# A decoder kernel on one core: the steps of its first phase in another order

## The chip, the core and the metric

The kernel runs on one core of a Trainium2 chip. The metric is device time in microseconds (us) from one launch, as the median of several runs. The engines are TensorE (PE, with its weight loads as PEld), VectorE (DVE), ScalarE (ACT), GpSimd (POOL) and SyncE (SP), which issues most DMAs. Each takes its instructions in the order in which the program holds them.

## The reference, cut to what matters

Two decoder layers over 16 sequences of 256 tokens, width 128; each sub-layer adds its input and is followed by a layer norm.

```
x = _layernorm(x + _L0_attn_ref(x, ...))            # 16 heads of 8, causal
x = _layernorm(x + _L0_xattn_ref(x, ctx_768, ...))  # 8 heads of 16, 64 context rows
x = _layernorm(x + _L0_ffn_ref(x, ...))             # 64 experts, top 6, at most 64 tokens each, plus a shared one
x = _layernorm(x + _L1_attn_ref(x, ...))            # 16 heads of 64, causal
x = _layernorm(x + _L1_xattn_ref(x, ctx_768, ...))
x = _layernorm(x + _L1_ffn_ref(x, ...))             # attention with nested widths
```

The change lies in the first two sub-layers and in the routing of the third: softmax of the gate scores, the six largest for every token, and for each expert the first 64 tokens that chose it.

## The kernel before, in words

There are three phases. **Phase one** does L0 (self-attention), L0X (cross-attention) and the router R for all sequences, phase two the experts, phase three the second layer. Phase one is a loop of eight bodies, unrolled in the program; a body takes two sequences, 0 and 1 (the numbers behind tile names), and the steps of both, with those of their routers, stand in one list. The list is a table of letters, `TURNS1`: A and B take the next step of the attention stream of sequence 0 and 1, C and D the next one of their router streams. `AHEAD1 = (33, 26, 0, 0)` says that the first 33 and 26 steps of A and B already belong to the next pair of sequences, so a body holds the end of one pair and the beginning of the next.

```
for turn in turns.split():
    k = "ABCD".index(turn[0])
    for _ in range(int(turn[1:] or 1)):
        out.append((streams[k][at[k]], 1 if at[k] < aheads[k] else 0))
        at[k] = (at[k] + 1) % len(streams[k])
```

Every engine walks this one list and issues its own part of each step, so the table sets the order on all of them. The steps, with the lines where they work:

- **Q**: projection on PE (L568 for L0, L564 for L0X), copied by ACT (L1028, L1026). **C**: DVE masks the keys for the heads (L1166), ACT casts queries and keys to bf16 (L1053, L1056). **V**: values (L606, L1063).
- **S**: a block of scores on PE (L671, causal mask L665; L648 for L0X), whose row maximum DVE takes (L1218). L0 has six S for a sequence, S0 to S5; L0X has one. **N**: the negated maxima turned on PE (L697) and cast by ACT (L1083); it waits for the last S.
- **T**: transposed scores less the maxima on PE (L786, L791, L774; L759 and L761 for L0X), and the exponential on ACT in two halves (L1095). L0 has four, T0 to T3; L0X one. **P**: probabilities times values on PE (L893; L880), copied by ACT after the last one (L1113).
- **A1**: heads turned on PE (L903), divided by their sums on DVE (L1254, L1256). **A2**: turned back (L912, L1116). **W**: output projection on PE (L947), residual and moments on DVE (L1262, L1131, L1136), the root on POOL. **L**: the norm on DVE (L1150). **XT**: its result turned on PE (L552) and copied by ACT (L1014) for the next projection.
- **K, CK**: context keys of L0X (L577) and their masks on DVE (L1174, L1176).
- Router: **XT** (L552), **R1**: gate scores on PE (L956), their maximum on DVE (L1284, L1287), exponential on ACT (L1120). **RN**: a chain of DVE instructions to the chosen experts (L1300 to L1315). **R2**: the choice turned (L964, L1125). **R3**: ranks on PE (L972) and keys on DVE (L1323 to L1326). **RL0 to RL3**: each two rounds of MAX and MATCH_REPLACE on DVE (L1337, L1341; in the last a copy, L1343), which keep the first tokens of every expert; RL0 waits for R3 of both sequences.

S and T share two PSUM units of two banks each (ring Q). An S takes one of them and gives it back when DVE has its maxima; a T takes both and gives each back when ACT has taken the exponential from it. So what decides when the next S or T of either sequence starts is the reduction or the exponential of the one before.

Of the kernel before, what the change touches and what calls it, by code (L numbers as in the profile page):

```python
# [13 lines left out]
SEQS, T, D = 16, 256, 128  # L14
# [92 lines left out]
def phase3_streams():  # L107
# [5 lines left out]
    return [main(s) for s in AB] + [front(s) for s in AB]  # L113


TURNS1 = ("B3 A2 B2 A2 B A C B A5 B A2 B A2 C B2 A2 B D A C D B3 A B D A B3 C D A2 C B D B D A2 B2 A3 B D A B "
          "A B2 A B A D B A2 B4 A B A B D A B A")
TURNS3 = ("B A B2 A2 B A B A2 B A5 B2 A2 B A2 B A2 B4 A B A5 B2 A2 B3 A B2 A B2 A2 B4 A2 B A3 B2 A2 B2 A B7 A "
          "B A B A C B2 A B2 A B2 A B A2 B A C A B2 A B A2 C B C A B A B A B A3 B A2 B2 D A B A3 B2 D A D A B "
          "A2 B A B D A B4 A B A2 B A B A B2 A B A B2 A B A B2 A4")  # L120
# [105 lines left out]
def decoder_program(nc, inp, out):  # L226
    ctx = ExitStack()
    with ctx:
# [157 lines left out]
        class Sync:  # L386


            def __init__(self, tag):
# [49 lines left out]

        plan = {"p1": interleaved(phase1_streams(), TURNS1, AHEAD1),  # L440
                "p3": interleaved(phase3_streams(), TURNS3, AHEAD3)}
# [1588 lines left out]
```

## Time and profile before

| what | value |
|---|---|
| device time, median of 3 runs | 2020.08 us (2018.52 to 2020.89) |
| span of the profiled execution | 2015.1 us |
| PE busy in the span | 1709.3 us (85%) |
| DVE busy | 1122.6 us (56%) |
| ACT busy | 894.8 us (44%) |
| POOL busy | 230.1 us (11%) |
| chain that ended last, by engine | PE 71%, DVE 13%, ACT 10% |

The page prints for the profiled execution its span, from the first to the last instruction, and no device time of its own; the runs' times lie 3.4 to 5.8 us above that span (launch and end), the median 5.0 us. A busy PE is one that has matmuls in flight, not one at its peak, and the shares are means over phases with different limits. Rounds of phase one are read from one L564 of sequence 1 to the next, the point where a body begins.

### The profile page before, as it was taken

What the parts mean: (1) busy time and instruction counts of PE and PEld (TensorE: products, weight loads), DVE (VectorE), ACT (ScalarE), POOL (GpSimd) and SP (SyncE); (2) the same over time, 40 slices, a digit from 0 to 9 for tenths busy, and PEclk for the clock granted to TensorE, in tenths of its full rate; (3) what the DMA queues carried; (4) which work ended last, traced back from release to release, by engine and by line L of the source; (5) the groups of instructions that cost most, each with busy time, mean ns of one, the idle gap of its engine ahead of it and who ended that gap; (6) DMA issues with size and microseconds to landing.
All of it is one profiled execution on the core that took longest, in us unless ns stands there. A gap on an engine that the chain in (4) does not pass through costs nothing.

```text
span 2015.1 us, 45063 instructions
## 1 busy us (share of the span) xinstructions
PE 1709.3 (85%) x19224; PEld 1111.5 (55%) x19224; DVE 1122.6 (56%) x2308; ACT 894.8 (44%) x1641; POOL 230.1 (11%) x392
## 2 busy tenths in 40 slices
PE   3778787778669599899899889989979989989985
PEld 2444444444468456556556656655745655665663
DVE  5566677766764453663663564465365366366343
ACT  2444445445422244454454454544455445435442
POOL 0000110001136200200100010010010010011000
PEclk9987889878979799899999999989989989999997
DMA  7300000000076500000000010010000000000000
GB/s 276 145 22 26 20 15 22 26 26 5 13 159 87 159 20 4 19 25 3 20 25 2 3 43 3 3 40 5 2 22 22 4 20 25 3 2 7 1 2 6
DMA packets 51303, 66.95 MB, mean 33 GB/s; under 512 B 6599, under 2 KB 41905, under 8 KB 50243
## 3 DMA queue, kind: packets, MB, share of 16 engines
q1 hardware_dynamic: 47971, 60.23, 9.2%
q0 software_dynamic: 2560, 3.46, 1.9%
q8 instruction: 155, 2.54, 0.5%
q10 hardware_dynamic: 576, 0.39, 0.1%
q14 instruction: 41, 0.34, 0.1%
HBM read 41.73 MB, written 24.12 MB: 33 GB/s over the span
## 4 chain that ended last, share of the span: by engine, by line
PE 71%; DVE 13%; ACT 10%; issue 3%; DMA 2%; POOL 1%; SPq 0%; ACTq 0%; DVEq 0%; POOLq 0%; PEldq 0%
PE psum L568 8%; PE psum L940 6%; PE psum L833 6%; PE psum L731 5%; DVE peak L1218 4%; ACT prob L1095 4%; PE psum L581 3%; PE psum L820 3%; PE psum L791 3%; PE psum L593 3%; PE psum L893 3%; PE psum L726 2%; PE psum L630 2%; PE psum L637 2%; DMA xz<-x_res 2%
## 5 line engine op out<-in xcount | busy, mean ns | idle before, releaser
L1095 ACT ACTIVATE prob<-psum 128x1024 f32<-128x1024 f32 (+2 forms) x384 | 339.9, 915 | 280.1 <-PE psum L720 96.8
L1218 DVE TENSOR_REDUCE peak<-psum 128x4 bf16<-128x1024 f32 (+2 forms) x176 | 210.1, 1219 | 57.5 <-PE psum L677 28.1
L1218 DVE TENSOR_REDUCE w_shared<-psum 128x4 bf16<-128x1024 f32 x128 | 155.5, 1227 | 142.3 <-PE psum L637 142.3
L1388 POOL TENSOR_TENSOR rstd<-moments,eps 128x2 f32<-128x2 f32 x80 | 15.6, 195 | 1347.7 <-DVE moments L1136 1347.7
L940 PE MATMUL psum<-w_late,qt 128*128 128x128 f32 x1024 | 140.7, 299 | 0.1
L940 PEld LDWEIGHTS psum<-w_late,qt 128*128 128x128 f32 x1024 | 132.4, 211 | 13.4 <-issue 10.9
L568 PE MATMUL psum<-xt,w_late 128*128 128x256 f32 x512 | 133.1, 404 | 5.6 <-ACT xt L1014 4.7
L731 PE MATMUL psum<-qt,kt 64*128 64x256 f32 x1024 | 131.4, 376 | 0.0
L833 PE MATMUL psum<-prob,v_big 128*64 128x256 f32 x1024 | 124.6, 385 | 0.0
L1201 DVE TENSOR_REDUCE w_shared<-psum 128x8 bf16<-128x512 f32 x64 | 41.3, 688 | 144.2 <-PE psum L644 144.2
L568 PEld LDWEIGHTS psum<-xt,w_late 128*128 128x128 f32 x512 | 93.1, 196 | 37.9 <-issue 12.7
L731 PEld LDWEIGHTS psum<-qt,kt 64*128 64x128 f32 x1024 | 98.6, 189 | 9.8
L791 PE MATMUL psum<-qt,kt 32*128 32x256 f32 (+1 forms) x1536 | 103.6, 392 | 0.0
L893 PE MATMUL psum<-prob,va 128*32 128x256 f32 (+1 forms) x1536 | 95.8, 379 | 2.1 <-ACT prob L1095 1.4
L1247 DVE TENSOR_TENSOR qt<-qt,psum 128x1024 f32<-128x1024 f32 x64 | 75.9, 1217 | 32.6 <-PE psum L920 32.6
L791 PEld LDWEIGHTS psum<-qt,kt 32*128 32x128 f32 x1536 | 86.6, 215 | 6.5
L833 PEld LDWEIGHTS psum<-prob,v_big 128*64 128x64 f32 x1024 | 67.9, 136 | 36.8 <-issue 7.3
L1053 ACT CAST qb<-qt 128x1024 bf16<-128x1024 f32 (+1 forms) x112 | 86.3, 770 | 1.3
L1083 ACT CAST shift_n<-psum 128x256 bf16<-128x256 f32 (+1 forms) x48 | 19.6, 408 | 150.0 <-PE psum L697 149.9
L1102 ACT COPY qt<-psum 128x512 f32<-128x512 f32 x64 | 37.5, 585 | 91.8 <-PE psum L833 91.8
L1038 ACT ACTIVATE kt<-psum,b_qk 128x256 f32<-128x256 f32 x128 | 53.7, 470 | 51.5 <-PE psum L581 51.1
L1023 ACT ACTIVATE qt<-psum,b_qk 128x256 f32<-128x256 f32 x128 | 53.7, 471 | 48.0 <-PE psum L568 47.6
(262 smaller groups left out, 3098.9 us busy)
## 6 DMA issues: line engine op xcount, KB each, us to landing
zd<-kx SPq DMA_DIRECT2D x24, 512.0 KB, 5.6
union<-zd SPq DMA_DIRECT2D x16, 768.0 KB, 4.8
xg<-union SPq DMA_DIRECT2D x16, 192.0 KB, 2.0
w_late<-in_w1T SPq DMA_DIRECT2D x1, 2816.0 KB, 12.7
kt<-in_w2T SPq DMA_DIRECT2D x4, 704.0 KB
union<-in_x SPq DMA_DIRECT2D x16, 128.0 KB, 2.2
union<-in_xT SPq DMA_DIRECT2D x16, 128.0 KB, 2.5
xtd<-x_out SPq DMA_DIRECT2D x16, 128.0 KB, 2.0
```

The costliest lines, as they stand in the source:

```text
L568: last = mm(bank[:, j * 256:(j + 1) * 256], w[:, c * 128:(c + 1) * 128], x, start=True, stop=True)
L581: last = mm(bank[:, j * 256:(j + 1) * 256], w1_qkv[:, c * 128:(c + 1) * 128], xt[s][:, :], start=True, stop=True)
L593: last = mm(bank[:, :], xt[s][:, t * 128:(t + 1) * 128], w1_qkv[:, 2048 + 512 * half:2560 + 512 * half], start=True, stop=True)
L731: last = mm(banks[:, u, j * 256:(j + 1) * 256], kt[s][r, c, ktile * 128:(ktile + 1) * 128], qt[s][r, c, :], start=False, stop=turned, skip ...
L791: last = mm(bank[:, 256 * k:256 * k + 256 - q0], km[a][s][r, g, 128 * k:128 * k + 128], qt[s][r, 0, q0:256], start=False, stop=turned or a ...
L833: last = mm(bank[64 * u:64 * u + 64, j * 256:(j + 1) * 256], v_big[s][:, k, h * 64:(h + 1) * 64], prob[s][:, slot + 2 * k + u, j * 256:(j ...
L893: last = mm(bank[32 * j:32 * j + 32, c + q0:c + 256], lhs, p, start=(g == 0 and k == 0), stop=(k == 1), skip_group_check=True)
L940: last = mm(bank[:, t * 128:(t + 1) * 128], qt[s][:, u, t * 128:(t + 1) * 128], w[:, u, :], start=(u == 0 and t == 0), stop=(u == 7), skip ...
L1053: copy(flat(qb[s][:, c, :]), flat(qt[s][:, c, :])).then_inc(y.q16[s], 1)
L1095: nc.scalar.activation(prob[s][:, slot + 2 * i:slot + 2 * i + 2, 0:n], v.pair(step, i)[:, :, 0:n], ACT.Exp, scale=a.scale).then_inc(v.free ...
L1218: nc.vector.tensor_reduce(dst, src, axis=AX.X, op=ALU.max).then_inc(v.free(step), 1)
L1247: tt(unit, unit, flat(v.pair(step)), ALU.mult).then_inc(v.free(step), 1)
```

## The change

The table `TURNS1` is replaced; nothing else. The streams, their inner order and `AHEAD1` are the same, so the same steps are done by the same instructions, and only their interleaving differs.

```
-TURNS1 = ("B3 A2 B2 A2 B A C B A5 B A2 B A2 C B2 A2 B D A C D B3 A B D A B3 C D A2 C B D B D A2 B2 A3 B D A B "
-          "A B2 A B A D B A2 B4 A B A B D A B A")
+TURNS1 = ("B2 A B A3 B2 A C B A2 B A2 B A2 C A B2 A B A D B C A D B3 C A D C A2 D A B2 A B2 D A D B A D B D A2 "
+          "B A B A B A2 B D B A B2 A2 B2 A B3 A B A B A B A")
```

Three places, word for word.

**VectorE, the score block of sequence 0.** `rec1` and `kt1` are A1 of L0X of sequence 1, `peak0` with L1218 the maxima of S0 to S5 of L0 of sequence 0, `summed1` its neighbour's W, `qt0` with L1284 and L1287 R1 of sequence 0. Before:

```order
L1254 RECIPROCAL rec1<-psum 128x16
L1256 TENSOR_TENSOR kt1<-psum,rec1 128x256
L1218 TENSOR_REDUCE peak0<-psum 128x8
L1218 TENSOR_REDUCE peak0<-psum 128x2x2 x2
L1218 TENSOR_REDUCE peak0<-psum 128x8
L1218 TENSOR_REDUCE peak0<-psum 128x2x2 x2
L1262 TENSOR_TENSOR summed1<-psum,x_res1 128x256
L1131 BN_STATS stats1<-summed1 128x6 x2
L1136 BN_AGGR moments1<-stats1 128x2 x2
L1284 TENSOR_REDUCE qt0<-psum 128x2
L1287 TENSOR_SCALAR qt0<-qt0 128x2
```

After:

```order
L1218 TENSOR_REDUCE peak0<-psum 128x8
L1254 RECIPROCAL rec1<-psum 128x16
L1256 TENSOR_TENSOR kt1<-psum,rec1 128x256
L1218 TENSOR_REDUCE peak0<-psum 128x2x2 x2
L1218 TENSOR_REDUCE peak0<-psum 128x8
L1218 TENSOR_REDUCE peak0<-psum 128x2x2
L1284 TENSOR_REDUCE qt0<-psum 128x2
L1287 TENSOR_SCALAR qt0<-qt0 128x2
L1218 TENSOR_REDUCE peak0<-psum 128x2x2
L1262 TENSOR_TENSOR summed1<-psum,x_res1 128x256
```

A1 now stands behind the first reduction and R1 ahead of the last, where the six reductions stood in one piece.

**VectorE, while sequence 1 does its four T.** `kx` is the table of keys that RL0 to RL3 work on, `kxb0` and `kt0` CK of sequence 0, `summed0` W of L0 of sequence 0. Before, from CK to the L of sequence 0 (L1150); A1 stands just ahead:

```order
L1174 TENSOR_TENSOR kxb0<-kt0,head_mask 128x512
L1176 TENSOR_TENSOR kt0<-kt0,slot_mask 128x128
L1337 MAX kx<-kx 128x8
L1341 MATCH_REPLACE kx<-kx 128x320
L1337 MAX kx<-kx 128x8
L1341 MATCH_REPLACE kx<-kx 128x320
L1262 TENSOR_TENSOR summed0<-psum,x_res0 128x256
L1131 BN_STATS stats0<-summed0 128x6 x2
L1136 BN_AGGR moments0<-stats0 128x2 x2
L1150 TENSOR_SCALAR x_tok0<-summed0,moments0,rstd0 128x128 x2
```

After, from RL2 to the same L; RL1 and ahead of it A1 stand before these rows:

```order
L1337 MAX kx<-kx 128x8
L1341 MATCH_REPLACE kx<-kx 128x320
L1337 MAX kx<-kx 128x8
L1341 MATCH_REPLACE kx<-kx 128x320
L1174 TENSOR_TENSOR kxb0<-kt0,head_mask 128x512
L1176 TENSOR_TENSOR kt0<-kt0,slot_mask 128x128
L1262 TENSOR_TENSOR summed0<-psum,x_res0 128x256
L1131 BN_STATS stats0<-summed0 128x6 x2
L1136 BN_AGGR moments0<-stats0 128x2 x2
L1150 TENSOR_SCALAR x_tok0<-summed0,moments0,rstd0 128x128 x2
```

Between A1 and W stood CK and one RL (RL1); now RL1, RL2 and then CK stand there. One of the two R3 that stood ahead of RL0 has moved up, into the score block of sequence 1, and RL3, which stood behind the L of sequence 1, now follows the L of sequence 0.

**TensorE, from the last T of sequence 1 to the cross scores of sequence 0 (L648).** `prob1` with L893 is P of sequence 1, `x_tok0` with L552 XT of sequence 0. Before:

```order
L774 MATMUL psum<-tri_t,ident_inf 32x2x128 x16
L893 MATMUL psum<-prob1,va1 32x256 x4
L893 MATMUL psum<-prob1,va1 32x128 x4
L552 MATMUL psum<-ident,x_tok0 128x128 x2
L893 MATMUL psum<-prob1,va1 32x256 x4
L893 MATMUL psum<-prob1,va1 32x128 x4
L564 MATMUL psum<-xt0,w_early 128x256
L903 MATMUL psum<-ident,qt1 128x128 x4
L648 MATMUL psum<-kxb0,qb0 128x512 x2
```

After:

```order
L774 MATMUL psum<-tri_t,ident_inf 32x2x128 x16
L552 MATMUL psum<-ident,x_tok0 128x128 x2
L893 MATMUL psum<-prob1,va1 32x256 x4
L893 MATMUL psum<-prob1,va1 32x128 x4
L893 MATMUL psum<-prob1,va1 32x256 x4
L893 MATMUL psum<-prob1,va1 32x128 x4
L564 MATMUL psum<-xt0,w_early 128x256
L903 MATMUL psum<-ident,qt1 128x128 x4
L577 MATMUL psum<-ctx_t1,w_early 128x64
L648 MATMUL psum<-kxb0,qb0 128x512 x2
```

P2 of sequence 1 stood ahead of XT and stands behind it now, so that two P lie between XT and the projection L564.

In the first T steps of sequence 0 the Q of sequence 1 (L568) moves from behind T0 to the place ahead of it, and R1 of sequence 0 (L956) leaves that place. The first two S of sequence 1 now stand between T1 and T2 of sequence 0 and the other four behind T3; before, three stood between T2 and T3 and three behind T3. Q of L0 of sequence 0 moves ahead of N and T of L0X of sequence 1, and RN of sequence 1 behind the second of its S.

## Rows read from the trace of the kernel before

**Rows 1.** Busy time by stretch: length, PE, PEld, DVE, ACT, POOL busy, granted clock, DMA, GB/s.

```profile
148.13:214.85 66.72, 52.74 (x713) 30.57 (x712) 45.42 (x114) 30.08 (x66) 6.45 (x12) 0.85 0.07 21
214.85:277.23 62.38, 49.03 (x713) 29.06 (x712) 45.46 (x114) 30.15 (x66) 6.45 (x12) 0.92 0.07 22
360.70:366.75 6.05, 5.46 (x57) 3.75 (x58) 1.99 (x9) 2.69 (x7) 1.60 (x3) 0.50 0.01 3
```

**Rows 2.** Chain of waits, seven rounds of phase one: shares by line.

```profile
by line: DVE peak L1218 14.7%; ACT prob L1095 9.2%; issue 6.9%; PE psum L791 6.2%; PE psum L893 5.9%; PE psum L568 4.7%; PE psum L671 4.4%; PE psum L665 3.7%; PE psum L880 3.6%; PE psum L903 3.0%; ACT qt L1113 2.8%; PE psum L786 2.7%; PE ps
```

**Rows 3.** Timeline, VectorE, first score block (start, length, engine, line, operation; idle before).

```profile
347.15 0.42 DVE L1262 TENSOR_TENSOR summed<-psum,x_res 128x256 f32<-128x256 f32 x1 [0.17 <-PE psum L947]
...
352.23 0.26 DVE L1254 RECIPROCAL rec<-psum 128x16 f32<-128x16 f32 x1 [0.50 <-PE psum L903]
352.52 0.42 DVE L1256 TENSOR_TENSOR kt<-psum,rec 128x256 f32<-128x256 f32 x1
353.70 6.94 DVE L1218 TENSOR_REDUCE peak<-psum 128x8 bf16<-128x1024 f32 x6 [0.76 <-PE psum L665]
...
365.04 0.29 DVE L1284 TENSOR_REDUCE qt<-psum 128x2 f32<-128x128 f32 x1 [3.15 <-PE psum L956]
365.36 0.17 DVE L1287 TENSOR_SCALAR qt<-qt 128x2 f32<-128x2 f32 x1
```

**Rows 4.** Timeline, TensorE, from N of sequence 0 to its second T.

```profile
360.70 0.51 PE L697 MATMUL psum<-neg_ident,peak 128*32 128x128 bf16 x12 [0.91 <-DVE peak L1218]
361.80 0.51 PE L786 MATMUL psum<-shift_n,sel_h 32*128 32x384 bf16 x4 [0.58 <-ACT shift_n L1083]
...
363.89 1.12 PE L956 MATMUL psum<-w_early,x_out 128*128 128x64 f32 x4
364.80 2.02 PE L568 MATMUL psum<-union,w_qkv 128*128 128x256 f32 x4
366.75 0.51 PE L786 MATMUL psum<-shift_n,sel_h 32*128 32x384 bf16 x4
```

**Rows 5.** Timeline, TensorE, from T of sequence 0 to T of sequence 1.

```profile
238.22 0.34 PE L786 MATMUL psum<-shift_n,sel_h 32*128 32x384 bf16 x4
...
241.23 0.34 PE L786 MATMUL psum<-shift_n,sel_h 32*128 32x384 bf16 x4 [0.60 <-ACT prob L1095]
...
243.53 0.39 PE L671 MATMUL psum<-kb,qb 32*128 32x512 bf16 x2 [0.23 <-ACT prob L1095]
...
248.19 0.33 PE L774 MATMUL psum<-tri_t,ident_inf 32*32 32x256 bf16 x16 [1.40 <-DVE peak L1218]
...
255.82 0.34 PE L786 MATMUL psum<-shift_n,sel_h 32*128 32x384 bf16 x4
```

**Rows 6.** Timeline, VectorE, first and last instruction of one RN.

```profile
368.61 0.16 DVE L1300 RECIPROCAL qt<-qt 128x2 f32<-128x2 f32 x1
...
371.29 0.29 DVE L1315 TENSOR_TENSOR qt<-qt 128x128 bf16<-128x128 f32 x1
```

**Rows 7.** Timeline, VectorE, during the T steps of sequence 1.

```profile
254.99 0.42 DVE L1323 TENSOR_TENSOR kx<-psum,x_in 64x256 f32<-64x256 f32 x1 [0.35 <-PE psum L972]
...
256.09 0.43 DVE L1323 TENSOR_TENSOR kx<-psum,x_in 64x256 f32<-64x256 f32 x1
...
261.43 0.48 DVE L1337 MAX8 kx<-kx 128x8 f32<-128x320 f32 x1
...
264.18 0.42 DVE L1262 TENSOR_TENSOR summed<-psum,x_res 128x256 f32<-128x256 f32 x1 [0.22 <-DVE kx L1341]
...
266.62 0.60 DVE L1150 TENSOR_SCALAR x_tok<-summed,moments,rstd 128x128 f32<-128x128 f32 x2 [1.09 <-POOL rstd L1391]
```

**Rows 8.** Timeline, TensorE, from XT of sequence 0 to its cross scores.

```profile
267.27 0.44 PE L552 MATMUL psum<-ident,x_tok 128*128 128x128 f32 x2 [0.40 <-DVE x_tok L1150]
267.84 0.86 PE L893 MATMUL psum<-prob,va 128*32 128x256 f32 x16
...
270.23 0.61 PE L648 MATMUL psum<-kxb,qb 128*128 128x512 bf16 x2 [0.18 <-ACT qb L1053]
```

## The prediction

> **What bounds the kernel now.** First the busy time by stretch [rows 1]. A round of phase one, one body for two sequences, takes 62.38 to 66.72 us, with PE busy for 49.03 to 52.74, DVE for about 45.4 and ACT for about 30.1: no engine is full, so a round is a chain of waits. Then that chain by line [rows 2]: the row maxima on DVE (L1218, 14.7%) and the exponentials on ACT (L1095, 9.2%) lead it, and the rest is short PE work. Both hand back the two units of ring Q, so the order of S and T, and whatever DVE does between two reductions, sets the pace. I cut the round into four stretches where this can be followed, and look at each for what ends last. Phases two and three keep every instruction and are left at no change.
>
> **Stretch 1, the score block of sequence 0.** The six reductions run without a gap, 6.94 us together, and the first waits 0.76 us for PE [rows 3]. DVE is the bound here. Before, A1 of L0X (0.26 + 0.42, with its start 0.71 us) was done ahead of them, with 0.50 us of waiting before it, and R1 (0.29 + 0.17, from start to end 0.49) behind W, with 3.15 us of waiting before it [rows 3]: both cost nothing, because DVE had nothing else to do. In the new order A1 stands behind the first reduction and R1 ahead of the last. N waits for the last reduction, so both lie on the path: +1.20. What is won is at the beginning: W of L0X waited 0.17 us for PE behind the reduction before it [rows 3]; PE comes to it earlier now, and L, the key mask and the first S follow W: −0.17. Sum **+1.0** a round. Bounds: +0.5, if a reduction now finds less to wait for at its beginning (less than the 0.76), and +1.2 without the gain.
>
> **Stretch 2, from N of sequence 0 to its second T.** In the short stretch in rows 1 the granted clock is 0.50, which is 1.2 GHz. N starts at 360.70, T0 at 361.80, R1 at 363.89, Q at 364.80, T1 at 366.75 [rows 4]: 6.05 us, PE-bound behind T0 (2.09 for T0, 0.91 for R1, 1.95 for Q). Now Q stands between N and T0, and R1 is gone from here. T0 then follows N after N's own length, about 0.4, and Q's 1.95: 2.4 instead of 1.10. From T0 to T1 the exponentials count instead of Q and R1: at the full clock one T follows the next after 3.01 us [rows 5], and T0 at half pace is 0.9 us longer, so 3.9 instead of 4.95. Together 6.3 for 6.05: **+0.25**. Bounds: at the full clock T0 comes 0.55 later (Q is then about as long as the wait for the cast that it fills, 0.58 [rows 4], and as much again) and T1 3.01 behind it in both orders, so +0.55; below, 0.
>
> **Stretch 3, from the second T of sequence 0 to the first T of sequence 1.** Before, at full pace: T1 at 238.22, T2 3.01 later, S0 of sequence 1 after 2.30 more (half of the exponentials), T3 4.66 behind that (three reductions), T0 of sequence 1 7.63 behind T3 (S, three more reductions, N, the cast): 17.60 [rows 5]. Now two S stand behind T1, then T2, T3, and four S. One reduction is 6.94 / 6 = 1.16. So T1 to S0 2.30; S0 to T2 4.66 − 1.16 = 3.50; T3 to the next T0 7.63 + 1.16 = 8.79. T2 to T3 has a new wait: PE's R2 of sequence 1 stands ahead of T3, RN of sequence 1 is on DVE behind the second reduction, and an RN takes 2.97 us [rows 6]. T2 starts when that reduction ends, so R2 can go 3.0 us behind it, and T3 some 0.3 later: 3.3. Queued behind R2 on PE are T3 and the four S. Sum 17.89: **+0.3**. Bounds −0.3 (RN is hidden, and N no longer waits for the two P that stood ahead of it) and +0.6.
>
> **Stretch 4, from T0 of sequence 1 to the cross scores of sequence 0.** Before, XT waits 0.40 us for L and stands 11.45 us behind T0 [rows 5, 8]; L comes 2.44 behind W on DVE, and W itself waits 0.22 for RL1 [rows 7]. So DVE's list between the last S and W sets XT. Out of it goes one R3 (256.09 − 254.99 = 1.10) and the wait of 0.35 ahead of it [rows 7]; in comes RL2, as long as RL1 (261.43 to 264.18, 2.75 with the 0.22: I take 2.6). W, L and XT come 1.15 later. PE waits for it: the P2 that stood ahead of XT (0.86 us, rows 8) stands behind it, so XT's wait grows from 0.40 to about 2.4. Then P2 also lies between XT and the projection: XT to the cross scores was 2.96 us with one P in between [rows 8]; a second adds 0.86, less about 0.15, because the cast that the scores waited 0.18 for is no longer last. **+1.85**. RL3, out of the rest of the round, frees DVE only where it waits for PE. Bounds +1.1 (the second P is hidden by the copies) and +2.4 (each RL can stall between its rounds; RL2 as long as RL1 with all its waits, and no gain at the scores).
>
> **The sum.** 1.0 + 0.25 + 0.3 + 1.85 = 3.4 us a round. Stretches 1, 3 and 4 need the router, which the first, partial body lacks, so they count in seven bodies; the last holds only the end of a pair, where R1 ahead of W adds about 0.3, and stretch 2 also counts in the first, 0.25. So 7 × 3.4 + 0.5 = 24 us, on a span of 2015.1: 2039. What lies around the span, 5.0 us to the median of 2020.08, is unchanged, so the time is **2044 us**. With all bounds: 1.3 to 4.75 a round, 2029 to 2054.
>
> **Rivals.**
> *TensorE's clock rises (the other side).* Two rounds with the same work, one at a mean granted clock of 0.85 and one at 0.92, differ by 4.34 us [rows 1]: 62 us for each unit of clock. The clock is at half around the score block and the T behind it, where PE has waited for reductions; A1 and R1 put PE work between the S there. If the half-clock stretches vanished, from the mean of about 0.885, a round would win up to 7 us; I take 5, because PE also waits at the full clock. Less the 3.4 that is 1.6 a round, 11 us: 2009. It decides from a mean clock of 0.885 + 3.4 / 62 = 0.94. Against it: stretch 4 adds two microseconds in which PE does nothing, and stretch 1 gets longer by as much as PE gets to do there.
> The Trainium skill, "TensorE: Matmul & The Clock Gate", Part 1, says that the slow clock is the default and that activity lifts it. By that rule stretch 1 speaks for this rival and stretch 4 against it; the stretch at 0.50 in rows 1, which follows a wait of 0.91 for a reduction, agrees with it, and no row shows where it would tip.
> *The later W is hidden.* If XT finds other work ahead of it, or the cross scores wait for something else, stretch 4 costs nothing: 1.55 a round, 11 us, 2031. For it: K and V of the context are free to be done there. Against: they stand behind XT in PE's list, and PE can't pass it.
> *Both insertions are hidden.* If also A1 and R1 fall into gaps of DVE, only stretches 2 and 3 are left, 0.55 a round: 2024, or 2020 with stretch 3 at its lower bound. For it: at half pace PE delivers the S more slowly. Against: 6.94 us for six reductions is no gap at all.
> That the steps are not moved is excluded by the order of the instructions.
>
> **Chances and range.** The forecast 0.68, the clock 0.12, the hidden W 0.12, both hidden 0.08. About 0.2% (4 us) is what a measurement of this kernel can tell from no change. Faster is the clock, 0.12; the same is both hidden, 0.08; slower are the forecast and the hidden W, 0.80. A clock that moves the other way by 0.01 would add 0.6 us a round, 4 us. The range runs from 2018, which takes in all but the clock, to 2058, the upper bound with such a loss.
>
> **What would show it.** Right, if in the new trace the six reductions of sequence 0 span about 8.1 us with L1254, L1256 and L1284 among them; if T1 stands 6 us or a little more behind N; if T0 to T0 stays near 20.6 to 21 at full pace; if PE's L552 of x_tok waits some 2 us for L1150 behind the last T of sequence 1; and if rounds of about 68 us show a clock of about 0.88. Wrong, if rounds stay at 62 to 67 us: then L552's wait tells whether stretch 4 was hidden, and the granted clock whether the rival has it.

## The result

The new order took 2045.78 us (median of 4 runs, 2043.05 to 2046.96) beside 2019.3 us for the kernel before in the same session (4 runs, 2011.79 to 2020.89). The ratio is 1.0135, with a 95% interval of 1.012 to 1.015: slower, by some 26 us. The profiled execution lasted 2043.05 us with a span of 2041.2, 26.1 us more than before.

The page of the new kernel: its span, the busy time of the engines, the granted clock in 40 slices, and the chain that ended last by engine.

```profile
span 2041.2 us, 45067 instructions
...
PE 1733.6 (85%) x19216; PEld 1118.9 (55%) x19224; DVE 1122.8 (55%) x2308; ACT 895.5 (44%) x1641; POOL 229.8 (11%) x392
...
PEclk9888788797859889999999989989989989999997
...
PE 69%; DVE 14%; ACT 8%; issue 4%; DMA 2%; POOL 2%; SPq 0%; ACTq 0%; DVEq 0%; POOLq 0%; PEldq 0%
```

DVE and ACT are busy for as long as before, to within 1 us. PE is busy 24.3 us longer with the same matmuls. The mean granted clock of the span fell from 0.929 to 0.913.

The busy time by stretch, as in [rows 1]: the longest and the shortest round.

```profile
84.33:155.11 70.78, 56.09 (x711) 31.66 (x711) 45.64 (x113) 30.20 (x66) 6.46 (x12) 0.81 0.06 20
...
426.51:492.65 66.14, 51.65 (x711) 29.14 (x711) 45.10 (x113) 30.09 (x66) 6.47 (x12) 0.87 0.07 21
```

The first of the seven rounds starts at 84.33 us (84.29 before), the last ends at 561.02 (536.71 before). So 24.3 of the 26.1 us lie in the seven rounds. Behind them, the last, partial body adds 2.5 us (from its L564 to the first matmul of phase two, L1550: 37.16 us, 34.66 before), and phases two and three take 0.7 less.

To see where in a round they lie, I cut each round where PE starts a known step and took the mean over the seven. *A* is the round's start (L564 of sequence 1), *S* the first score block step of sequence 0 (L671), *N* its L697, *T0* and *T1* its first two T (L786), *t* the first T of sequence 1, *X* XT of sequence 0 (L552), *C* the cross scores (L648). All in us; rows for the experiments come below.

| | A–S | S–N | N–T0 | T0–T1 | T1–t | t–X | X–C | C–A | round |
|---|---|---|---|---|---|---|---|---|---|
| before, mean | 9.68 | 8.06 | 1.10 | 4.83 | 19.35 | 11.45 | 2.98 | 7.19 | 64.63 |
| after, mean | 9.13 | 10.55 | 2.31 | 3.31 | 18.95 | 12.82 | 4.20 | 6.82 | 68.10 |
| before, at full clock | 9.31 | 7.80 | – | – | 17.60 | 11.45 | 2.96 | 7.00 | |
| after, at full clock | 9.02 | 9.19 | 1.46 | 3.00 | 17.45 | 12.65 | 3.63 | 6.77 | |

The lower two lines are typical lengths (each within 0.05 us of the mean) of those stretches whose granted clock was 0.94 to 1.00. In the kernel before, N to T1 was never at the full clock. A round grew by 3.47 us, against 3.4 in the prediction.

**The score block, S to N.** VectorE in the one round in which it ran at the full clock. `peak` is the maximum of an S, `rec` and `kt` A1, `qt` R1. Columns as in [rows 3].

```profile
436.94 1.22 DVE L1218 TENSOR_REDUCE peak<-psum 128x8 bf16<-128x1024 f32 x1 [2.59 <-PE psum L665]
438.08 0.25 DVE L1254 RECIPROCAL rec<-psum 128x16 f32<-128x16 f32 x1
...
438.71 4.60 DVE L1218 TENSOR_REDUCE peak<-psum 128x4 bf16<-128x1024 f32 x4
443.23 0.28 DVE L1284 TENSOR_REDUCE qt<-psum 128x2 f32<-128x128 f32 x1
...
443.62 1.22 DVE L1218 TENSOR_REDUCE peak<-psum 128x4 bf16<-128x1024 f32 x1
```

A1 and R1 stand among the reductions, nothing waits behind the first one, and the six reach from 436.94 to 444.84: 7.9 us instead of 6.94 [rows 3]. In five of the seven rounds the block looked otherwise. TensorE in the block of the fourth round:

```profile
300.55 0.61 PE L671 MATMUL psum<-kb,qb 32*128 32x512 bf16 x2 [0.80 <-issue]
...
302.66 1.06 PE L903 MATMUL psum<-ident,qt 128*128 128x128 f32 x4
...
308.06 1.12 PE L956 MATMUL psum<-w_early,x_out 128*128 128x64 f32 x4
...
311.41 0.51 PE L697 MATMUL psum<-neg_ident,peak 128*32 128x128 bf16 x12 [0.20 <-DVE peak L1218]
```

From 300.55 on no matmul waits, up to the 0.20 us ahead of N: PE itself is the bound, at half pace. Busy time by stretch, first this block, then the block at the full clock, and then N to T1 in two rounds:

```profile
300.55:311.41 10.86, 10.60 (x79) 5.09 (x79) 8.27 (x11) 2.17 (x9) 0.00 (x0) 0.50 0.08 24
435.70:444.89 9.19, 6.73 (x80) 3.43 (x78) 7.88 (x11) 2.10 (x9) 0.00 (x0) 0.94 0.10 30
...
378.25:384.42 6.17, 4.79 (x54) 3.10 (x55) 4.21 (x14) 2.72 (x6) 1.60 (x3) 0.68 0.01 3
444.89:449.35 4.46, 3.07 (x54) 1.99 (x55) 3.11 (x9) 2.72 (x6) 1.60 (x3) 1.00 0.00 0
```

At 0.50, which is 1.2 GHz, PE is busy for 10.60 of 10.86 us with the same work that takes 6.73 us at 0.94. So the block takes 10.86 us, where it took 9.19 with VectorE as its bound. In the kernel before, PE was busy for 5.52 us of a block at the full clock: A1 and R1 are the work that has come in.

**N to T1.** TensorE, as in [rows 4]:

```profile
378.25 0.51 PE L697 MATMUL psum<-neg_ident,peak 128*32 128x128 bf16 x12 [0.23 <-DVE peak L1218]
378.69 2.08 PE L568 MATMUL psum<-union,w_qkv 128*128 128x256 f32 x4
380.69 0.51 PE L786 MATMUL psum<-shift_n,sel_h 32*128 32x384 bf16 x4
...
384.42 0.34 PE L786 MATMUL psum<-shift_n,sel_h 32*128 32x384 bf16 x4 [1.38 <-ACT prob L1095]
```

Q stands between N and T0 (2.44 us), and T1 waits for ACT, no longer for PE work.

**T1 to t.** TensorE in the fourth round, at the full clock, as in [rows 5]; L964 is R2 of sequence 1:

```profile
316.88 0.34 PE L786 MATMUL psum<-shift_n,sel_h 32*128 32x384 bf16 x4 [1.38 <-ACT prob L1095]
...
319.19 0.39 PE L671 MATMUL psum<-kb,qb 32*128 32x512 bf16 x2 [0.46 <-ACT prob L1095]
...
322.55 0.34 PE L786 MATMUL psum<-shift_n,sel_h 32*128 32x384 bf16 x4 [0.20 <-DVE peak L1218]
...
325.35 0.30 PE L964 MATMUL psum<-ident_b,qt 128*64 128x128 bf16 x2 [0.75 <-DVE qt L1315]
325.58 0.34 PE L786 MATMUL psum<-shift_n,sel_h 32*128 32x384 bf16 x4
...
334.32 0.34 PE L786 MATMUL psum<-shift_n,sel_h 32*128 32x384 bf16 x4
```

R2 waits 0.75 us for RN, and T3 comes behind it, 3.03 us behind T2. (In an S or a T the mask stands first or last, according to the step ahead of it in the list: this T3 begins with L786, the one in rows 5 with L774.) The whole is 17.44 us against 17.60 [rows 5].

**t to the cross scores.** VectorE, as in [rows 7] (RL1 and RL2 without a gap, then CK, then W), and TensorE, as in [rows 8]:

```profile
337.73 0.48 DVE L1337 MAX8 kx<-kx 128x8 f32<-128x320 f32 x1
...
343.08 0.69 DVE L1174 TENSOR_TENSOR kxb<-kt,head_mask 128x512 bf16<-128x512 f32 x1
...
343.89 0.42 DVE L1262 TENSOR_TENSOR summed<-psum,x_res 128x256 f32<-128x256 f32 x1
...
346.32 0.60 DVE L1150 TENSOR_SCALAR x_tok<-summed,moments,rstd 128x128 f32<-128x128 f32 x2 [1.10 <-POOL rstd L1391]
```

```profile
346.98 0.44 PE L552 MATMUL psum<-ident,x_tok 128*128 128x128 f32 x2 [2.38 <-DVE x_tok L1150]
347.34 2.12 PE L893 MATMUL psum<-prob,va 128*32 128x256 f32 x32
...
351.79 0.38 PE L648 MATMUL psum<-kxb,qb 128*128 128x512 bf16 x1
```

The two RL take 5.35 us, 2.67 each. W follows CK at once, so VectorE's list is the bound, and XT waits 2.38 us for its norm (0.40 before, rows 8). Behind that wait PE is slow: P2 and P3, which take 0.86 each at full pace [rows 8], take 2.12 together, and the way to the cross scores is 4.81 us. Busy time of two such stretches, X to C, at the full clock and behind a fall of it:

```profile
482.25:485.88 3.63, 3.39 (x42) 2.22 (x44) 1.95 (x6) 2.59 (x7) 0.73 (x1) 1.00 0.00 0
210.54:215.39 4.85, 4.76 (x42) 3.19 (x44) 1.83 (x6) 1.79 (x5) 0.72 (x1) 0.65 0.00 0
```

### The profile page after: what moved, and what is told of

The parts are those of the page before. It is cut to its first block, busy times and chain, and to the rows that moved or that the text cites. A ratio compares the mean times of both kernels' runs of the same rounds, so it can differ in the third digit from the quotient of the medians.

```text
span 2041.2 us, 45067 instructions
## 1 busy us (share of the span) xinstructions
PE 1733.6 (85%) x19216; PEld 1118.9 (55%) x19224; DVE 1122.8 (55%) x2308; ACT 895.5 (44%) x1641; POOL 229.8 (11%) x392
## 3 DMA queue, kind: packets, MB, share of 16 engines
q0 software_dynamic: 2560, 3.46, 1.9%
## 4 chain that ended last, share of the span: by engine, by line
PE 69%; DVE 14%; ACT 8%; issue 4%; DMA 2%; POOL 2%; SPq 0%; ACTq 0%; DVEq 0%; POOLq 0%; PEldq 0%
PE psum L568 7%; PE psum L940 6%; PE psum L833 6%; PE psum L731 5%; DVE peak L1218 4%; PE psum L581 3%; PE psum L820 3%; ACT prob L1095 3%; PE psum L593 3%; PE psum L893 3%; PE psum L791 3%; PE psum L726 2%; PE psum L630 2%; PE psum L637 2%; PE psum L671 2%
## 5 line engine op out<-in xcount | busy, mean ns | idle before, releaser
L1218 DVE TENSOR_REDUCE peak<-psum 128x4 bf16<-128x1024 f32 (+2 forms) x176 | 210.2, 1218 | 101.7 <-PE psum L665 37.6
L1218 DVE TENSOR_REDUCE w_shared<-psum 128x4 bf16<-128x1024 f32 x128 | 155.5, 1227 | 142.2 <-PE psum L637 142.2
L568 PE MATMUL psum<-xt,w_late 128*128 128x256 f32 x512 | 133.0, 404 | 5.6 <-ACT xt L1014 4.7
L568 PEld LDWEIGHTS psum<-xt,w_late 128*128 128x128 f32 x512 | 93.0, 195 | 37.9 <-issue 12.7
L893 PE MATMUL psum<-prob,va 128*32 128x256 f32 (+1 forms) x1536 | 99.0, 389 | 0.6 <-ACT prob L1095 0.6
```

The costliest lines, as they stand in the source:

```text
L568: last = mm(bank[:, j * 256:(j + 1) * 256], w[:, c * 128:(c + 1) * 128], x, start=True, stop=True)
L893: last = mm(bank[32 * j:32 * j + 32, c + q0:c + 256], lhs, p, start=(g == 0 and k == 0), stop=(k == 1), skip_group_check=True)
L1218: nc.vector.tensor_reduce(dst, src, axis=AX.X, op=ALU.max).then_inc(v.free(step), 1)
```

## The experiments

The theory: each move costs what the prediction says of it, and the part of a stretch that is longer than that is the clock. The rival: the moves themselves cost something else, or one of them (the wait it opens) is what brings the clock down. The edits are shown in the list of steps that the table unrolls to (step, layer, sequence); in the kernels whose list is edited all line numbers are lower by one. Means over seven rounds, in us, from the one profiled execution of each; times (medians) and ratios from the runs. The kernel before was run again beside each group of experiments, with medians from 2017.9 to 2021.7 us, so kernels are compared by their ratios.

| | A–S | S–N | N–T0 | T0–T1 | T1–t | t–X | X–C | C–A | round | half clock | time | ratio to before |
|---|---|---|---|---|---|---|---|---|---|---|---|---|
| before | 9.68 | 8.06 | 1.10 | 4.83 | 19.35 | 11.45 | 2.98 | 7.19 | 64.63 | 14.3 | | |
| after | 9.13 | 10.55 | 2.31 | 3.31 | 18.95 | 12.82 | 4.20 | 6.82 | 68.10 | 23.0 | 2045.8 | 1.0135 (1.012–1.015) |
| before + RL places | 9.85 | 8.18 | 1.09 | 4.74 | 19.14 | 14.07 | 3.50 | 6.98 | 67.56 | 18.6 | 2042.4 | 1.0104 (1.0075–1.0134) |
| before + P2 behind XT | 9.87 | 8.20 | 1.10 | 4.82 | 19.93 | 11.43 | 3.63 | 6.77 | 65.74 | 18.1 | 2027.2 | 1.0026 (1.0013–1.0039) |
| after, RL, A1, P2 back | 9.95 | 9.53 | 2.17 | 3.61 | 19.94 | 13.72 | 3.60 | 6.95 | 69.45 | 28.5 | 2060.1 | 1.0198 (1.0179–1.0217) |
| after, A1 and R1 back | 9.82 | 8.58 | 2.45 | 3.84 | 19.96 | 12.47 | 3.86 | 6.80 | 67.78 | 21.7 | 2042.3 | 1.0100 (1.0081–1.0119) |
| after, P back | 9.76 | 10.75 | 2.42 | 3.28 | 18.25 | 12.81 | 4.00 | 7.04 | 68.31 | 21.2 | 2048.9 | 1.0152 (1.0125–1.0179) |
| after, R1 back | 9.07 | 9.95 | 2.45 | 3.53 | 19.79 | 12.95 | 4.25 | 7.07 | 69.07 | 23.5 | 2049.6 | 1.0138 (1.0107–1.0170) |
| after, Q back | 9.09 | 10.12 | 1.05 | 4.24 | 20.88 | 12.46 | 4.16 | 7.07 | 69.06 | 23.0 | 2047.9 | 1.0139 (1.0111–1.0167) |
| before, R1 behind N | 9.32 | 8.02 | 1.49 | 3.96 | 19.28 | 11.45 | 2.98 | 7.35 | 63.86 | 13.8 | 2015.9 | 0.9983 (0.9967–0.9999) |
| after, RL2 and RL3 back | 9.82 | 10.18 | 2.45 | 3.80 | 19.15 | 12.00 | 3.63 | 6.77 | 67.80 | 22.3 | 2041.8 | 1.0107 (1.0090–1.0124) |
| after, P2 back | 9.03 | 10.44 | 2.45 | 3.66 | 18.60 | 12.67 | 3.37 | 6.80 | 67.02 | 21.1 | 2039.4 | 1.0091 (1.0074–1.0108) |
| after + spare work | 9.11 | 9.12 | 2.44 | 3.70 | 19.43 | 12.99 | 3.82 | 7.07 | 67.68 | 17.5 | 2036.8 | 1.0074 (1.0057–1.0092) |
| before + spare work | 9.64 | 7.87 | 1.10 | 4.94 | 19.73 | 11.37 | 3.26 | 7.02 | 64.93 | 10.8 | 2026.2 | 1.0031 (1.0009–1.0054) |

"Half clock" is how long PE ran at 1.2 GHz in a round, on the mean: for every stretch twice its length times what its mean granted clock lacks to 1, as the clock has these two levels, and summed. The clock is printed to two digits, so the sum is good to about 0.4 us.

**The kernel before, with the RL where the new order has them.**

```diff
 A10 L0 0
+RL1 R 1
 K0 L0X 0
...
 P0 L0 1
+RL2 R 1
 CK0 L0X 0
...
-RL1 R 1
 W0 L0 0
 P1 L0 1
 L0 L0 0
+RL3 R 1
 T30 L0 1
...
-RL2 R 1
 A10 L0 1
...
-RL3 R 1
 P0 L0X 0
```

> The kernel before, with RL1, RL2 and RL3 alone moved to where the new order has them (RL1 behind A1 of sequence 0, RL2 ahead of CK, RL3 behind L of sequence 0). If W is set by VectorE's list: an RL of 2.6 us more lies between the last S and W, 0.2 of it in a wait that W had anyway, so from T0 of sequence 1 to XT 13.9 us instead of 11.45, the rest of the round unchanged: 67 us for 64.6, the time 2036. Rival, the later W is hidden behind other work: 11.5 us, rounds of 64.6, 2019 to 2021.

t to X grew by 2.62 us, as one more RL ahead of W should (2.67). These three steps alone bring 2.9 of the 3.47 us a round. The time, 2042, is 6 us above the expectation: X to C was to stay and took 3.50, 4.58 in the two rounds at a clock of 0.50 there. In the whole change t to X grew by 1.37; the prediction put the difference down to the R3 that moves up (1.10 and a wait of 0.35, rows 7), which no run here moved by itself.

**The kernel before, with P2 behind XT.**

```diff
 T30 L0 1
+XT0 L0X 0
 P2 L0 1
-XT0 L0X 0
 P3 L0 1
```

> The kernel before, with P2 of sequence 1 alone moved behind XT. If the second P lies on the path from XT to the cross scores: 3.7 us there instead of 2.98, XT at the same time, the round 0.7 longer, the time about 2024. Rival, the copies of ScalarE hide it: no change, 2019.

X to C grew by 0.65 us, as expected, and is 3.63 in all seven rounds. The round grew by 1.1 instead of 0.7 and the time is 2027 instead of 2024: T1 to t, with no moved step in it, took 0.58 more, and the half-clock time rose from 14.3 to 18.1 us.

**The new order, with the RL, A1 of sequence 0 and P2 put back.** R3, CK and V of stretch 4 stay where the new order has them.

```diff
 P3 L0 0
+N0 L0 1
+T00 L0 1
 RL0 R 1
-N0 L0 1
 A10 L0 0
-RL1 R 1
-T00 L0 1
-RL2 R 1
 K0 L0X 0
...
 T20 L0 1
+RL1 R 1
 W0 L0 0
...
-RL3 R 1
 T30 L0 1
+P2 L0 1
 XT0 L0X 0
-P2 L0 1
 P3 L0 1
...
+RL2 R 1
 A10 L0 1
...
 L0 L0 1
+RL3 R 1
 P0 L0X 0
```

> The changed kernel, with the RL steps, A1 of sequence 0 and P2 where they stood before; all else as changed. If stretch 4 costs what its two parts show (12.82 and 4.20 us now, 11.45 and 2.98 before): both back, 2.6 us off a round of 68.1, the time about 2027. Rival, the half clock takes it back elsewhere: rounds above 67 us, 2036 or more.

The costliest moves were undone, and the kernel became the slowest of all. Busy time by stretch: its second round, its sixth, and t to X in that one.

```profile
152.37:217.36 64.99, 51.43 (x711) 29.56 (x711) 44.28 (x111) 30.09 (x66) 6.44 (x12) 0.87 0.07 21
...
430.00:501.68 71.68, 58.35 (x711) 34.56 (x711) 45.21 (x114) 30.23 (x66) 6.44 (x12) 0.76 0.06 19
...
477.06:491.31 14.25, 13.54 (x207) 9.26 (x207) 7.63 (x25) 5.98 (x11) 0.90 (x2) 0.66 0.02 5
```

The first two rounds, 65.19 and 64.99 us, are about what the theory gave. From the third on the granted clock falls to 0.76 to 0.80, and the same instructions take 69.30 to 71.68. VectorE's W (now L1261) shows what is late in a slow round:

```profile
488.22 0.42 DVE L1261 TENSOR_TENSOR summed<-psum,x_res 128x256 f32<-128x256 f32 x1 [3.86 <-PE psum L946]
```

It waits 3.86 us for PE's output projection (0.22 before, and for RL1, rows 7), and PE is busy for 13.54 of the 14.25 us. Here the bound went over from VectorE to a TensorE with a granted clock of 0.66. So the rival that the clock takes the gain back holds; how the four slow rounds came to repeat, one like the other, I can't say from these rows.

**The new order, with A1 and R1 of the score block put back**, and the P of L0X ahead of that A1 with them.

```diff
 T00 L0X 1
+P0 L0X 1
 C0 L0 0
 XT0 R 0
-P0 L0X 1
+A10 L0X 1
 S0 L0 0
 V0 L0 0
-A10 L0X 1
 S1 L0 0
...
-R10 R 0
 S5 L0 0
...
 T00 L0 0
+R10 R 0
```

> The changed kernel, with P of L0X of sequence 1 ahead of the masks and of the router's XT, A1 behind them and ahead of S0, and R1 of sequence 0 behind T0, all as before. If only VectorE's 1.2 us count: from S0 to N 9.4 instead of 10.55 us, 2037. If the pace of TensorE counts too, which has 1.42 us of waiting ahead of the router's XT and then works at half clock: 8.1 us as before, the round 2.0 to 2.4 shorter less what R1 behind T0 adds (0.3), 2031.

S to N fell by 1.97, to 0.5 above before. In three rounds its clock was 0.50, and it took 9.37 to 9.38 us, with PE busy for 8.77: half pace lengthens this block without A1 and R1 too, and with them by 1.48 more. But A–S grew by 0.69, T0 to T1 by 0.53 and T1 to t by 1.01, so the round won 0.32 alone, and the time, 2042, is above both expectations. Not all that was given back is clock. P and A1 are now done in A to S, which takes 9.62 at the full clock instead of 9.02. And with R1 behind T0, T2 comes later; TensorE, T1 and T2 of sequence 0 at the full clock:

```profile
244.53 0.35 PE L785 MATMUL psum<-shift_n,sel_h 32*128 32x384 bf16 x4 [0.79 <-ACT prob L1094]
...
250.88 0.34 PE L785 MATMUL psum<-shift_n,sel_h 32*128 32x384 bf16 x4 [0.21 <-DVE peak L1217]
```

T2 stands 6.35 us behind T1, where the new order has 5.67 (316.88 and 322.55 above).

**Only the P ahead of that A1 put back**, to see whether PE's wait ahead of the router's XT (1.4 us for a norm, behind which the block starts slowly) is what brings the clock down there.

```diff
 T00 L0X 1
+P0 L0X 1
 C0 L0 0
 XT0 R 0
-P0 L0X 1
 S0 L0 0
```

> The changed kernel, with P of L0X of sequence 1 alone moved ahead of the router's XT (and of the casts C), where it fills TensorE's wait; A1 and R1 stay among the reductions. If the half clock in the score block comes from that wait: from S0 to N about 9.2 us instead of 10.55, as in the one round where the clock was full, 2037. If VectorE alone sets the block: 10.5 us, unchanged, 2046.

The block still took 10.85 to 10.87 us in six of seven rounds, with PE busy for 10.60 of them. So the time is the rival's, but not for its reason: VectorE alone does not set the block. TensorE ahead of it, first in the new order, then with the P back:

```profile
365.39 0.69 PE L552 MATMUL psum<-ident,union 128*128 128x128 f32 x2 [1.43 <-DVE union L1150]
```

```profile
370.59 1.08 PE L879 MATMUL psum<-prob,vx 128*64 128x256 f32 x8 [1.22 <-ACT prob L1094]
371.60 0.44 PE L551 MATMUL psum<-ident,union 128*128 128x128 f32 x2
373.64 0.61 PE L670 MATMUL psum<-kb,qb 32*128 32x512 bf16 x2 [1.60 <-issue]
```

XT waits no more for the norm, but the P ahead of it now waits 1.22 us for the exponential and the first S another 1.60 after the XT. So it is not this wait at this place; that PE waits at all ahead of the block is not taken away by this edit. In the kernel before, Q of L0 (L568) stood between that T and its P and filled the time; the new order has it ahead of N and T. That move by itself was not tried. A to S is 9.62 at the full clock here too, so it is the P that costs 0.6 there.

**Only R1 put back.**

```diff
 S4 L0 0
-R10 R 0
 S5 L0 0
...
 T00 L0 0
+R10 R 0
```

> The changed kernel, with R1 of sequence 0 alone moved back behind T0. By VectorE's list the score block gets 0.5 us shorter; from T0 to T1 R1 adds nothing while the exponentials last longer than the T (3.0 us at the full clock), and 0 to 0.3 at half. Round 0.2 to 0.5 shorter, 2043 to 2044. If PE's half pace sets the block, R1 off PE takes 1.1 us off it: 2039.

S to N fell by 0.60, a little more than R1's 0.49 [rows 3], and the next stretches gave it back: in the profiled execution, at 2055.0 us the slowest of four (from 2041.4), the round grew by 0.97. By its ratio the kernel is as fast as the new order, and neither gain that was expected came. A part of it is order again: the first S of sequence 1 stands 2.81 us behind T1 in six of seven rounds, instead of 2.31.

**Only Q put back behind T0.**

```diff
 N0 L0 0
+T00 L0 0
 Q0 L0 1
-T00 L0 0
```

> The changed kernel, with Q of L0 of sequence 1 alone moved back behind T0. From N to T0 1.1 us instead of 2.31; from T0 to T1, at half pace T0 and Q, 4.0 instead of 3.31, at the full clock 3.0: together 5.1 or less instead of 5.62, the round 0.5 shorter, 2042. Rival, Q ahead of T0 hides the cast of the maxima and costs nothing: no change, 2046.

N to T1 fell by 0.33 (0.5 was expected), but T1 to t grew by 1.93, and by its ratio the kernel is as fast as the new order. The half-clock time is the same, 23.0 us, and in the one round where T1 to t ran at 0.97 it took 19.19 us instead of 17.45. So it is mostly not the clock that took this back. VectorE from the key mask of sequence 1 to its first score maxima, first here (second round, T1 at 180.00), then in the new order (T1 at 316.88):

```profile
180.29 1.23 DVE L1165 TENSOR_TENSOR kt<-qt,slot_mask 128x1024 f32<-128x1024 f32 x1 [1.40 <-ACT qt L1027]
...
184.93 2.35 DVE L1217 TENSOR_REDUCE peak<-psum 128x8 bf16<-128x1024 f32 x2
```

```profile
314.62 1.21 DVE L1166 TENSOR_TENSOR kt<-qt,slot_mask 128x1024 f32<-128x1024 f32 x1
...
319.99 2.42 DVE L1218 TENSOR_REDUCE peak<-psum 128x8 bf16<-128x1024 f32 x2 [0.73 <-PE psum L665]
```

The mask needs Q, and behind it RN and R1 stand ahead of the maxima. With Q late, the mask starts 0.29 us behind T1 instead of 2.26 ahead of it, and the maxima 4.93 behind T1 instead of 3.11. The first S comes 3.46 behind T1 in every round, whatever the clock. In the old order the first S stood behind T2, 5.31 us behind T1 at the full clock, so there was time for Q.

**The kernel before, with R1 behind N** (PE then does it while ACT casts, instead of between T0 and Q).

```diff
 N0 L0 0
+R10 R 0
 T00 L0 0
-R10 R 0
```

> The kernel before, with R1 of sequence 0 moved from behind T0 to between N and T0, so that it fills TensorE's wait for the cast of the maxima (0.58 us) and leaves T0 to T1, which is PE-bound at half pace. From N to T0 1.3 us instead of 1.10, from T0 to T1 4.0 instead of 4.83: the round 0.4 to 0.6 shorter, the time about 2015. Rival: VectorE's part of R1, behind W, holds up ScalarE ahead of the exponential of T0: no gain, 2019 or more.

As expected: N to T0 1.49, T0 to T1 3.96, together 0.48 less. With 2015.9 us and a ratio of 0.9983 (0.9967 to 0.9999) it is the fastest kernel of this study, though by hardly more than such a measurement can tell. Its first and last round, with the same list, are 62.12 us at a clock of 0.92 and 67.03 at 0.82.

**The new order, with only RL2 and RL3 put back.**

```diff
 T00 L0 1
-RL2 R 1
 K0 L0X 0
...
-RL3 R 1
 T30 L0 1
...
 C0 L0X 0
+RL2 R 1
 A10 L0 1
...
 L0 L0 1
+RL3 R 1
 P0 L0X 0
```

> The new order with RL2 and RL3 alone put back (RL2 behind the XT of sequence 0, RL3 behind the L of sequence 1); everything else as changed. If VectorE's list is what makes XT late: T of sequence 1 to XT from 12.8 back to about 11.5 us, XT to the cross scores as in the new order, 4.2, a round about 66.8 and the time about 2036 us. If a gain in one stretch is given back through the granted clock, as in the runs before: the stretch is still shorter, by less than 1 us, the round stays at 68 to 69 and the time at 2044 or above, with a mean granted clock below 0.913.

Between the two. t to X fell by 0.82, in its first round, at the full clock, to 11.04; but A–S took 0.69 and T0 to T1 0.49. The 0.69 is RL3, which stands ahead of A1 of the next pair: A2 now waits 1.34 us for it (0.38 in the new order), and A to S takes 9.73 at the full clock instead of 9.02. The round won 0.30.

**The new order, with only P2 put back ahead of XT.**

```diff
 T30 L0 1
+P2 L0 1
 XT0 L0X 0
-P2 L0 1
 P3 L0 1
```

> The new order with P2 of sequence 1 alone put back ahead of the XT of sequence 0. P2 then fills PE's wait for L: T of sequence 1 to XT stays at 12.8 us, XT to the cross scores falls from 4.2 to about 3.5, a round 67.5, the time about 2041 us. If the gain is given back through the clock: the stretch is shorter as said, and the round stays at 68 to 69, 2045 us or above.

About as expected: t to X stays (12.67), X to C falls by 0.83, the time to 2039.4. Of the 0.83, 0.57 is half-clock time that is gone from there. TensorE:

```profile
345.33 0.44 PE L551 MATMUL psum<-ident,x_tok 128*128 128x128 f32 x2 [1.60 <-DVE x_tok L1149]
...
348.31 0.38 PE L647 MATMUL psum<-kxb,qb 128*128 128x512 bf16 x1 [0.17 <-issue]
```

P2 fills 0.78 us of PE's wait (2.38 to 1.60), and in this round the cross scores come 2.98 us behind XT, as before. In the other six, also at the full clock, they come 3.23 to 3.60 behind it.

**Spare matmuls in PE's waits, in both orders.** The same edit in the new order and in the one before. The results don't change, since the real work overwrites them.

```diff
+        spare = {"XT": (3, nc.tensor.transpose, lambda: (ident[:, :], ident[:, :]), {}), "N": (6, nc.tensor.matmul, lambda: (neg_ident[:, :], neg_ident[:, :]), dict(start=True, stop=True))}
         def tensor_step(pe, v, step):
-            kind, a, s = step[0], step[1], step[2]
-            y, mm = v.y, nc.tensor.matmul
+            kind, a, s, y, mm = step[0], step[1], step[2], v.y, nc.tensor.matmul
+            if v.tag == "p1" and kind in spare: pe.wait_ge(*v.may_fill(step)); [spare[kind][1](v.bank(step)[:, 0:128], *spare[kind][2](), **spare[kind][3]) for _ in range(spare[kind][0])]
```

> The new order with spare matmuls: ahead of its wait for the norm every XT of phase one turns the identity three times into its own bank, and every N, ahead of its wait for the last maximum, does six matmuls of 128 columns into its own; the real work overwrites them. At the full clock that is about 0.66 and 0.35 us of PE work, most of it inside waits that are 2.4, 1.4 and about 0.9 us long now. Theory: the order costs about 1.5 us a round at the full clock and the rest of the 3.5 is clock. If the spare work lifts the clock, the round falls to 65 to 66.5, the time to 2025 to 2036 us with a clock of 0.93 or more, and the difference to the next kernel (the old order with the same spare work) is about 10 us. Rival: the order costs 3.4 us at any clock; the difference to the next kernel is 24 us. If the clock doesn't move, the spare work is simply added where a wait is shorter than it: 2045 to 2055 us.

> The order before with the same spare matmuls. Its wait ahead of the XT of sequence 0 is only 0.4 us, so up to 0.3 us of spare work is not covered there and as much at other XT: a round 64 to 66, the time 2016 to 2030 us. By the theory the difference to the new order with the same spare work shrinks from 26 to about 10 us; by the rival it stays at 24.

TensorE, XT of sequence 0 in the new order with the spare work (L541):

```profile
345.91 0.55 PE L541 MATMUL psum<-ident 128*128 128x128 f32 x3
346.75 0.44 PE L552 MATMUL psum<-ident,x_tok 128*128 128x128 f32 x2 [0.29 <-DVE x_tok L1150]
```

Busy time by stretch: a typical round and the last of the new order, then a typical round of the order before.

```profile
152.61:220.81 68.20, 56.39 (x747) 33.59 (x747) 45.51 (x113) 30.00 (x66) 6.45 (x12) 0.85 0.07 20
492.49:558.22 65.73, 50.80 (x747) 31.43 (x747) 45.24 (x113) 30.12 (x66) 6.45 (x12) 0.95 0.04 12
```

```profile
149.00:213.87 64.87, 51.64 (x747) 32.05 (x747) 45.45 (x114) 30.11 (x66) 6.46 (x12) 0.92 0.07 21
```

PE was kept busier, and the half-clock time fell in both orders, from 23.0 to 17.5 and from 14.3 to 10.8 us a round. The block of the new order is down to 9.12 us, its length at the full clock, in all seven rounds, and X to C to 3.64 in six. The spare work of the router's XT lies in just the wait ahead of the block that was 1.43 us. So filling PE's waits lifted the clock in these two places, in the block from 0.50 in five rounds to 0.85 or more in all. But t to X and T1 to t took more half-clock time, and the round won only 0.42: 67.68, above the 65 to 66.5 of the theory. In the profiles the orders still differ by 2.75 us a round, far from the 1.5 of my theory and nearer to the rival. By the medians they differ by 10.6 us, which is the theory's number; but the ten runs of the order before lie in two groups, five from 2015.8 to 2022.9 and five from 2029.6 to 2035.2, and the profiled one took 2021.7. The two don't agree, so this pair does not settle the share of the clock.

## Why the prediction was right, and which terms were not

The time was 2045.8 where 2044 was forecast, and a round grew by 3.47 where 3.4 was. That closeness is partly luck: stretches 1 and 4 cost 1.68 us a round more than was said, stretches 2 and 3 and C to A 1.63 less. The two ends missed as well, 0.04 us for 0.25 in the first body and 2.5 for 0.3 in the last. Of the prediction's own signs, the six reductions and XT's wait came as named, and T1 5.62 us behind N instead of 6 or a little more; rounds of about 68 us came too, but at a clock of 0.83 on the mean, not 0.88. The terms, with the order's own part (full clock after less full clock before) and the rest, which is what half-clock time adds:

| stretch | predicted | order, at full clock | clock | measured |
|---|---|---|---|---|
| 1: A to N | +1.0 | +1.10 | +0.84 | +1.94 |
| 2: N to T1 | +0.25 | never at full clock before | | −0.31 |
| 3: T1 to t | +0.3 | −0.15 | −0.25 | −0.40 |
| 4: t to C | +1.85 | +1.87 | +0.72 | +2.59 |
| rest: C to A | 0 | −0.23 | −0.14 | −0.37 |
| sum | 3.4 | 2.59 | 1.17 | 3.45 |

**Stretch 1** was right in its mechanism and its size where it was worked out, at full pace: +1.10 for +1.0, and the six reductions span 7.9 us where 8.1 was named. What failed is the step "DVE is the bound here". It holds at the full clock only. The new order has more PE work in the block (busy for 6.73 us at 0.94, 5.52 before), and in five of seven rounds PE did it at half pace, 10.60 us of work in 10.86 us, so that PE was the bound. The prediction had this sentence, "stretch 1 gets longer by as much as PE gets to do there", but under a rival, and not as a price: it is +0.84.

**Stretch 2** was worked out at half pace, with T1 3.9 us behind T0. In the first round, where T0 ran at half pace for longest, N to T1 is 2.45 + 3.90 = 6.35 us, +0.30 on the 6.05 of [rows 4]: the term as predicted. On the mean T1 stands 3.31 behind T0, because Q now stands where the clock is low and it has risen by the time of T0 in most rounds. The term had the wrong sign.

**Stretch 3**: the first three steps were right to 0.3 (T1 to S0 2.31 for 2.30, S0 to T2 3.36 for 3.50, T2 to T3 3.03 for 3.3). R2 does wait for RN, but for 0.75 us. The last step is 8.74 for 8.79. At the full clock the sum is −0.15, inside the bounds, and nothing was lost in the new wait; with the clock's part it is −0.40, just below the lower bound of −0.3.

**Stretch 4** was right in every step at the full clock: XT 1.20 us later behind t at the full clock (1.15), XT's wait 2.38 (about 2.4), the second P 0.67 (0.7), RL1 and RL2 2.67 each (2.6). The runs in the old order show each by itself: with the RL places alone t to X grows by 2.62, with P2 alone X to C by 0.65. What R3 gives back, 1.45 in the prediction, no run shows by itself; 2.67 − 1.20 leaves 1.47 for it. Not in the sum was what half clock adds, 0.57 of it in X to C, where PE is at half pace behind that wait.

**C to A** was left at nothing and won 0.37, 0.23 of it at the full clock. RL3, which is gone from there, is not the reason: with it back C to A is 6.77 too. The maxima of the cross scores stand behind A1 on VectorE; they started 0.64 us behind C before and 0.42 now, in most rounds. With P2 alone behind XT, in the old order, C to A is 6.77 in all seven rounds. So a part of the 0.67 that the second P costs is won back here. The prediction said of RL3 that its going "frees DVE only where it waits for PE". That held in C to A, but in A to S of the new order RL3 would cost 0.69 (the run with RL2 and RL3 back).

**The rivals.** The clock did not rise; it fell, 0.929 to 0.913. It costs a round 1.17 us outside stretch 2: 8.6 us of half-clock time there cost 2.6 us before, and 20.2 us cost 3.8 now. So a microsecond at half clock has no one price: 0.30 us for each before, where more than half of it lies in T1 to t, 0.19 now, where nearly half of it lies in a block that VectorE bounds nearly as much. The Trainium skill, "TensorE: Matmul & The Clock Gate", Part 1, under HAM oscillation, reckons the penalty as half of the throttled time. By that rule, as an estimate, the 20.2 − 8.6 us more would have cost 5.8 us a round; the rows bear out 1.17, a fifth. The prediction's own price, 62 us for each unit of mean clock, comes out at 60 between two rounds of the kernel with RL, A1 and P2 back (6.69 us between 0.87 and 0.76), but at 25 between two rounds with the spare work (2.47 us between 0.85 and 0.95). That the later W is hidden fell with XT's wait of 2.38, that both insertions are hidden with the 7.9 us of the block.

What is shown: the later W (the three RL) and the second P behind XT, each moved without the rest in the order before; that PE at half pace bounds the block, by its rows, and that it doesn't when PE has more to do in the waits ahead of it (the block took 9.12 us with the spare work). What stays open is why the half-clock time falls where it does. Taking back a part of the change moved some of it to other stretches four times (RL, A1 and P2; A1 with R1; R1; RL2 with RL3), and the move suspected of it, XT ahead of that P, was not it. But the clock is not all that kept these runs from a gain: Q and R1 behind T0, P ahead of the router's XT and RL3 ahead of the next pair cost time at the full clock, because the steps around them have moved. The next suspect is the Q that no longer stands between T and P there.

## What to carry to other kernels

Price each move in the stretch where it lands, at that stretch's own clock, and then ask of every stretch what bounds it if TensorE runs at half pace: work moved into a block that VectorE bounds is free for PE only as long as PE gets through the whole block at half pace in that time (here it needed 10.60 us for a block of 9.19). Test a move in the order that has the fewest other changes, and look at every round by itself, since the same instructions gave rounds of 65.0 and 71.7 us. Undoing the costliest part of a bad change needn't help, since a step put back lands in a list that has changed around it. Move steps in the version that was fast, one at a time, as with R1 behind N.

## What the runs showed of the hardware

The same list of instructions runs in rounds of very different length within one execution, and it can settle in the long ones: 65.19, 64.99, 69.30, then 71.67 or 71.68 four times in the kernel with RL, A1 and P2 back, with granted clocks of 0.87, 0.87, 0.80 and 0.76. With the spare work the rounds of the order before were 64.85 to 64.87 six times running.

The granted clock of the span goes with the time from run to run: over the 39 runs of the kernel before that were made beside the others it lay between 0.919 (2026.2 us) and 0.931 (2010.8 us), some 1.1 us for each 0.001 by a straight line through all 39. Between kernels it says less: the new order with the spare work had 0.931 and 0.933 in two runs and took 2036.8 and 2036.9 us, 26 us more than the kernel before at 0.931.

Spare matmuls that nobody needs can shorten a kernel: 0.55 to 0.90 us of them ahead of each XT and 0.5 to 0.8 ahead of each N brought the new order from 2045.8 to 2036.8 us (from a ratio of 1.0135 to 1.0074), though the kernel before went from 2021.3 to 2026.2 with the same ones. Ahead of the XT of sequence 0 the first has a wait of 2.38 us to put them in, the second one of 0.40.
